# Order of work in a fused two-layer network: splits and comparison buffers in the experts' blocks, tile work of the wide attention in four pieces

### Which function is being tuned?

```python
x = x + narrow_attention(layernorm(x), ctx)      # 16 heads of 16
x = x + experts(layernorm(x))                    # top 2 of 8, silu(g) * u, width 176
x = x + wide_attention(layernorm(x), ctx)        # 16 heads of 128, RMS-normed q and k
x = x + ffn(layernorm(x))                        # ternary weights

# wide attention
q = rmsnorm((x @ Wq).reshape(B, Sq, H, D), gq)
k = rmsnorm((ctx @ Wk).reshape(B, Skv, H, D), gk)
v = (ctx @ Wv).reshape(B, Skv, H, D)
out = softmax(q k^T * scale) v @ Wo

# ternary weights, by groups of 64
scale = clip(mean(abs(w)), 1e-8);  w_ternary = clip(round(w / scale), -1, 1) * scale
```

### What does the change do?

In the experts' blocks, ScalarE's two splits of a round move ahead of its copy of the product. The comparison results `above` and `below` get two buffers each, used in turn, and VectorE's wait for GpSimd goes back by one piece. In the wide attention, the addition of the two expert rows is cut into two stages with a semaphore for each row transfer. The first addition, the second, the statistics and the normalisation stand in four successive units and ahead of the key normalisation in VectorE's list. All later stages on all engines lag by one unit more. The load of the context copy moves to the end of the sync engine's list, one tile later.

```diff
@@ experts
-        above = sb("above", [P, NG, ROWGROUP])
-        below = sb("below", [P, NG, ROWGROUP])
+        above = sb("above", [P, 2, NG, ROWGROUP])
+        below = sb("below", [P, 2, NG, ROWGROUP])
@@ scalar
+                    if r < SPLITS // 2:
+                        split_high(2 * r, 2 * r + 2)
                     if AHEAD + r < following.heads:
                         product_high(AHEAD + r)
-                    if r < SPLITS // 2:
-                        split_high(2 * r, 2 * r + 2)
@@ vector, compare_piece
-                    else:
-                        dve.wait_ge(ternary_made, t)
-                    dve.tensor_tensor(above[:], piece, bound[:, 0, groups, None].to_broadcast(full),
+                    elif t >= 2:
+                        dve.wait_ge(ternary_made, t - 1)
+                    dve.tensor_tensor(above[:, t % 2], piece, bound[:, 0, groups, None].to_broadcast(full),
@@ attention_wide, sync
-                pipeline(sp, TILES, 2, [(0, load), (1, store_mid), (3, store), (1, load_res)], 3)
+                pipeline(sp, TILES, 2, [(0, load), (1, store_mid), (3, store), (1, load_res), (1, load_cdup)], 3)
@@ tensor
-                pipeline(pe, UNITS, PER, [(7, project), (6, turn_x), (8, turn_keys), (9, scores), (10, turn_probs),
-                                          (8, turn_queries), (11, output), (10, mix)], 2)
+                pipeline(pe, UNITS, PER, [(8, project), (7, turn_x), (9, turn_keys), (10, scores), (11, turn_probs),
+                                          (9, turn_queries), (12, output), (11, mix)], 2)
@@ scalar
-                pipeline(act, UNITS, PER, [(7, square), (6, x_high), (8, copy_keys), (10, copy_probs),
-                                           (8, copy_queries), (10, y_high), (9, exps)], 2)
+                pipeline(act, UNITS, PER, [(8, square), (7, x_high), (9, copy_keys), (11, copy_probs),
+                                           (9, copy_queries), (11, y_high), (10, exps)], 2)
@@ vector
-                def add_experts(u):
+                def add_expert(i):
+                    def add(u):
...
+                        if i == 0:
+                            dve.wait_ge(x_in_t[s], 16 * (u.j + 1))
+                            dve.wait_ge(share_out, t + 1)
+                        else:
                             dve.wait_ge(first_added, t + 1)
+                        dve.wait_ge(rows_in[s][i], 16 * (u.j + 1))
...
-                pipeline(dve, UNITS, PER, [(7, sum_squares(KEY)), (6, x_low), (7, sum_squares(QUERY)),
-                                           (7, normalise(KEY)), (9, maxima), (7, normalise(QUERY)), (9, shift),
-                                           (5, layer_norm_apply), (4, add_experts), (4, layer_norm), (10, y_low), (9, sum_probs),
-                                           (11, add_residual)], 2)
+                pipeline(dve, UNITS, PER, [(8, sum_squares(KEY)), (7, x_low), (8, sum_squares(QUERY)),
+                                           (3, add_expert(0)), (4, add_expert(1)), (5, layer_norm), (6, layer_norm_apply),
+                                           (8, normalise(KEY)), (10, maxima), (8, normalise(QUERY)), (10, shift),
+                                           (11, y_low), (10, sum_probs), (12, add_residual)], 2)
@@ gpsimd
-                pipeline(pool, UNITS, PER, [(7, root), (5, split_ctx), (4, layer_norm_root), (9, scale_probs), (0, fetch)], 2)
+                pipeline(pool, UNITS, PER, [(8, root), (6, split_ctx), (5, layer_norm_root), (10, scale_probs), (0, fetch)], 2)
```

More of the change, by code:

```diff
@@ L1380, in compare_piece @@
                         dve.wait_ge(bound_made, 2)
-                    else:
-                        dve.wait_ge(ternary_made, t)
-                    dve.tensor_tensor(above[:], piece, bound[:, 0, groups, None].to_broadcast(full),
+                    elif t >= 2:
+                        dve.wait_ge(ternary_made, t - 1)
+                    dve.tensor_tensor(above[:, t % 2], piece, bound[:, 0, groups, None].to_broadcast(full),
                                       ALU.is_gt).then_inc(above_made, 1)
-                    dve.tensor_tensor(below[:], piece, bound[:, 1, groups, None].to_broadcast(full),
+                    dve.tensor_tensor(below[:, t % 2], piece, bound[:, 1, groups, None].to_broadcast(full),
                                       ALU.is_lt).then_inc(below_made, 1)
@@ L1464, in ternary_piece @@
                     pool.wait_ge(above_made, t + 1)
-                    pool.tensor_tensor(above[:], above[:], below[:], ALU.subtract).then_inc(sign_made, 1)
+                    pool.tensor_tensor(above[:, t % 2], above[:, t % 2], below[:, t % 2], ALU.subtract).then_inc(sign_made, 1)
                     pool.wait_ge(sign_made, t + 1)
                     pool.tensor_tensor(ternary[:, t * PIECE:(t + 1) * PIECE].rearrange("p (g n) -> p g n", n=ROWGROUP),
-                                       above[:], scale[:, t * NG:(t + 1) * NG, None].to_broadcast(full),
+                                       above[:, t % 2], scale[:, t * NG:(t + 1) * NG, None].to_broadcast(full),
                                        ALU.mult).then_inc(ternary_made, 1)
@@ L1620, in attention_wide @@
         stored = [sem(f"stored{i}") for i in range(2)]
-        rows_in = [sem(f"rows_in{i}") for i in range(2)]
+        rows_in = [[sem(f"rows_in{i}{k}") for k in range(2)] for i in range(2)]
         mid_stored = [sem(f"mid_stored{i}") for i in range(2)]
@@ L1660, in load, with load_cdup @@
                     sp.dma_start(ct[:, s, :], ctxt_v[:, bass.ds(t, 1), :].rearrange("p a n -> p (a n)")).then_inc(ct_in[s], 16)
+                def load_cdup(u):
+                    t, s = u.n, u.m
                     wait(sp, y_made, (t - 1) * NQ)
@@ L1868, in y_low @@
                     dve.tensor_tensor(y_by_bank(1), y_ps[:, :, 0:PAIRS, :], f32(y_by_bank(0)), ALU.subtract).then_inc(y_lo, 1)
-                def add_experts(u):
[L1871 to L1878, removed]
+                def add_expert(i):
+                    def add(u):
+                        t, s, q = tile_of(u)
+                        if q != 0:
+                            return
+                        if i == 0:
+                            dve.wait_ge(x_in_t[s], 16 * (u.j + 1))
+                            dve.wait_ge(share_out, t + 1)
+                        else:
                             dve.wait_ge(first_added, t + 1)
+                        dve.wait_ge(rows_in[s][i], 16 * (u.j + 1))
                         dve.scalar_tensor_tensor(out=xt[:, s, :], in0=rows[:, s, i, :], scalar=row_share[:, s, i:i + 1],
-                                                 in1=xt[:, s, :], op0=ALU.mult, op1=ALU.add).then_inc(added, 1)
+                                                 in1=xt[:, s, :], op0=ALU.mult,
+                                                 op1=ALU.add).then_inc((first_added, second_added)[i], 1)
+                    return add
                 def layer_norm(u):
@@ L1984, in fetch_rows @@
                     pool.indirect_dma_start(rows[:, s, i, :], None, ys[:, :],
-                                            bass.IndirectOffsetOnAxis(ap=row_slot[:, s, i:i + 1], axis=0)).then_inc(rows_in[s], 16)
+                                            bass.IndirectOffsetOnAxis(ap=row_slot[:, s, i:i + 1], axis=0)).then_inc(rows_in[s][i], 16)
                 pool.memset(squares[:], EPS).then_inc(made, 1)
-                pipeline(pool, UNITS, PER, [(7, root), (5, split_ctx), (4, layer_norm_root), (9, scale_probs), (0, fetch)], 2)
+                pipeline(pool, UNITS, PER, [(8, root), (6, split_ctx), (5, layer_norm_root), (10, scale_probs), (0, fetch)], 2)
 def ffn_ternary(nc, x_in, x_out, ternary, w1, w2, ident, minus_half):
```

### What did one profiled run look like?

One profiled execution on the slowest core, in us unless ns is written; L12 is line 12 of the kernel. 1 busy time (PEld: TensorE's weight loads), 2 busy tenths in 40 slices (PEclk: granted clock), 3 DMA queues, 4 the chain that ended last, 5 costly groups with the idle time before them and its releaser, 6 DMA issues. The chain is left out here.

```text
span 940.7 us, 20797 instructions
## 1 busy us (share of the span) xinstructions
PE 800.8 (85%) x6004; PEld 665.0 (71%) x6004; DVE 658.2 (70%) x1597; ACT 515.6 (55%) x1156; POOL 530.9 (56%) x763
## 2 busy tenths in 40 slices
PE   1678899874768999469999999999999999859997
PEld 1556776654747787347888888888888888747886
DVE  4488887744755677257877787877887877526884
ACT  2467677534545954225555555555555555416664
POOL 6479888733036789246556555556555555205663
PEclk9899999885569999779999999999999999989999
DMA  3711110007602333210111111110011111001221
GB/s 109 192 40 54 41 45 29 23 17 286 256 28 78 101 99 91 82 34 13 37 44 43 42 42 42 36 42 30 31 29 42 42 43 41 6 20 61 72 70 54
DMA packets 59294, 58.46 MB, mean 62 GB/s; under 512 B 14458, under 2 KB 55806, under 8 KB 58466
## 3 DMA queue, kind: packets, MB, share of 16 engines
q1 hardware_dynamic: 55826, 48.42, 16.3%
q0 software_dynamic: 3408, 9.31, 3.7%
HBM read 42.11 MB, written 15.60 MB: 61 GB/s over the span
## 5 line engine op out<-in xcount | busy, mean ns | idle before, releaser
L1940 POOL TENSOR_TENSOR w_rnorm<-w_ssq,minus_half 128x4 f32<-128x4 f32 x128 | 128.7, 1016 | 12.5 <-DVE w_ssq L1844 10.5
L1933 POOL TENSOR_TENSOR w_pn<-w_probs,w_rsums 128x256 f32<-128x256 f32 x64 | 39.2, 613 | 130.7 <-DVE w_rsums L1852 130.7
L1763 PE MATMUL w_o_ps<-w_weights,e_weights 128*128 128x256 f32 x768 | 107.9, 290 | 1.4 <-DVE e_weights L1868 1.4
L1714 PE MATMUL w_q_ps<-w_weights,w_xnt 128*128 128x512 f32 x384 | 102.3, 402 | 0.6 <-DVE w_qn L1860 0.6
L1763 PEld LDWEIGHTS w_o_ps<-w_weights,e_weights 128*128 128x128 f32 x768 | 96.4, 192 | 1.7 <-DVE e_weights L1868 1.7
L1844 DVE TENSOR_REDUCE w_ssq<-w_squares 128x4 f32<-128x516 f32 x128 | 86.3, 686 | 13.2 <-ACT w_squares L1791 10.2
L1714 PEld LDWEIGHTS w_q_ps<-w_weights,w_xnt 128*128 128x128 f32 x384 | 73.0, 192 | 20.2 <-DVE w_qn L1860 1.9
L1812 ACT CAST e_weights<-w_y_ps 128x512 fp32r<-128x512 f32 x64 | 37.7, 589 | 89.9 <-PE w_y_ps L1752 89.8
L1860 DVE TENSOR_TENSOR w_kn<-w_k_ps,w_rnorm 128x512 f32<-128x512 f32 x64 | 44.2, 691 | 51.7 <-POOL w_rnorm L1940 51.5
L666 POOL TENSOR_TENSOR n_kb<-n_kt,n_mask 128x512 f32<-128x512 f32 x64 | 64.8, 1043 | 5.3 <-ACT n_kt L512 5.3
L1448 POOL DMA_INDIRECT e_xb<-normed_scratch,e_source x39 | 40.8, 1046 | 46.6 <-DVE e_source L1328 35.0
(11 more groups left out here) (265 smaller groups left out, 2117.7 us busy)
## 6 DMA issues: line engine op xcount, KB each, us to landing
rows_scratch<-e_yb SPq DMA_DIRECT2D x39, 128.0 KB, 1.8
n_xt<-in_x_dram SPq DMA_DIRECT2D x16, 128.0 KB, 2.4
n_xres<-in_x_dram SPq DMA_DIRECT2D x16, 128.0 KB, 2.0
x_scratch<-n_xres SPq DMA_DIRECT2D x16, 128.0 KB, 1.7
w_weights_raw<-in_w_wo_dram SPq DMA_DIRECT2D x1, 2048.0 KB, 13.6
w_weights_raw<-in_w_wq_dram SPq DMA_DIRECT2D x1, 2048.0 KB, 13.5
normed_scratch<-ternary SPq DMA_DIRECT2D x4, 512.0 KB, 12.7
w_xt<-x_scratch SPq DMA_DIRECT2D x16, 128.0 KB, 2.1
```

Source lines behind the costliest of these rows:

```text
L1714: mm = pe.matmul(q_ps[:], xnt[:, a, k, :], wq[:, b, k, cols], start=(a + b + k == 0), stop=(b == 1 and k == DK - 1))
L1763: mm = pe.matmul(o_ps[:, 0:DIM], y[:, a, h, :], w.product(b, q * QUAD + h), start=(q + h + a + b == 0), stop=(q == NQ - 1 and h == QUAD - ...
L1940: pool.tensor_tensor(rnorm[:, i, :], ssq[:, i, :], minus_half[:].to_broadcast([P, QUAD]), ALU.pow).then_inc(rnorm_made, 1)
```

### How long did it take before?

| | before |
|---|---|
| time, median of 3 | 941.14 us |
| profiled execution: time | 942.49 us |
| profiled execution: span | 940.7 us |
| PE busy | 800.8 us (85%) |
| VectorE busy | 658.2 us (70%) |
| GpSimd busy | 530.9 us (56%) |
| ScalarE busy | 515.6 us (55%) |
| VectorE idle before the key normalisation (64 of them, released by GpSimd's norms) | 51.7 us |
| wide attention, GpSimd waits for VectorE's mean and variance (480 to 800 us, 12 times) | 36.3 us |
| span of the experts' blocks | about 265 to 389 us |
| span of the wide attention | about 393 to 820 us |

### What did the forecast say?

It took TensorE as the bound, with little idle time left to win in any of three stretches. The terms -2 - 1.5 - 2 + 0.7 = -4.8 us gave 936.3 us, with a range of 931.0 to 941.6 us.

### Did it help?

Change in run time: -0.57%.

The kernel took 936.79 us with the change (median of 5 runs, 932.61 to 939.98) against 941.14 us before (5 runs, 940.74 to 941.76). The ratio is 0.9943 with a 95% interval of 0.9922 to 0.9965. In a second comparison, with 12 runs of it beside 23 of the kernel before, the medians were 937.05 and 942.43 us and the ratio 0.9948 (0.9928 to 0.9969). So it is faster by about half a per cent. The profiled execution has a span of 936.8 us, against 940.7 us.

The account below looks back on a forecast made before the run.

Parts of the forecast that it names:

- Its size, forecast at -2 us: Wide attention: PE busy 13.21 of 13.35 us leaves 1%, at most some 4 us of about 400 us; counted as -2 us.
- the low half of the mixed values: Wide attention: the four pieces move from ahead of it into VectorE's wait for the norms, 0.8 us a unit; counted -2 us.
- The strongest way to a slower kernel: Wide attention: longest piece (0.75 us) overruns shortest gap (0.6 us), delaying key normalisation; 946.6 us; 0.10 for slower by over 0.2%.
- The fill: Wide attention's start: GpSimd's context split comes behind a 1.10 us row fetch, less 0.5 us for an early addition; +0.7 us.
- The comparison buffers: Experts' comparisons: second buffers remove VectorE's 9.8 us wait for ternary pieces, but PE waited only 4.2 us; -1.5 us.
- The splits: Experts' early rounds: two casts move into ScalarE's wait, 0.6 us a round, about a third reaching PE; -2 us over ten rounds.

### Why was the prediction right, and where it missed?

The forecast was 936.3 us with a range of 931.0 to 941.6 us, and the kernel took 936.79 us (937.05 us in a second comparison). The direction and the size of the whole came out as forecast, the size in part by luck. Two terms held, two missed, and one gain was not foreseen.

- **Main cause.** The wide attention's new order is the largest single source, with 1.8 to 2.0 us in its steady units. With that change alone the kernel took 940.32 us against 941.95 us, a ratio of 0.9977 (0.9957 to 0.9998). Its 48 steady units (of 64, a unit being four heads of a tile) took 306.3 us instead of 308.1 us. Before, VectorE did 1.8 us of tile work in one unit, ahead of the sums of the probabilities. GpSimd's product, which needs the sums, came late, and TensorE waited 0.5 us for it in five units between 440 and 800 us, 2.5 us in all. With the new order that wait is gone.
- **Its size, forecast at -2 us: held, in part by a choice.** The argument was that TensorE was 99% busy, so at most some 4 us could be won. That bound kept the term small and was sound: TensorE was idle for 4.7 us in the steady units before and for 2.2 us after. The 2 us below the bound were chosen and not worked out. The forecast also named the low half of the mixed values as what the tile work held up. TensorE's list from 440 to 800 us has no wait for it; what it waited for came behind it, the product with the sums.
- **It takes both halves.** With the tile work moved but uncut, the steady units took 306.8 us, but the start grew by 2.0 us, as a key projection waited 1.79 us there and the granted clock then fell to half, and the time was 942.52 us against 941.95 us. With the work cut but left at its old place, TensorE's wait was gone too, but its products were drawn out by 2.2 us. VectorE's query normalisation, which the next query products depend on, ended later in two of eight units (3.55 us into the unit instead of 3.2). That this is why was not tested by itself. The steady units took 307.9 us and the time was 941.54 us against 942.43 us, a ratio of 1.0002 (0.9975 to 1.0028). The strongest way to a slower kernel that was named, a piece that overruns the gap and delays the key normalisation, did show itself at the start of the uncut one. The cut pieces did not do it.
- **The fill, forecast at +0.7 us: mis-sized, nothing came that stands out.** The fill is the start of the wide attention, until its first units are through. The mechanism was there. GpSimd's context split came behind a row fetch of 1.24 us, and the first key projection began 16.4 to 16.6 us after the last output product of the experts in the three traces with the new order, and 15.8 to 16.5 us in three with the old. But the delay was given back: the fourth key projection came 4.70 us after the third instead of 6.03. The probabilities of unit 8 came 87.88 to 88.24 us after the last row copy with the new order, and 87.85 to 88.39 us with the old.
- **The comparison buffers, forecast at -1.5 us: right, with a part that was missing.** The buffers let VectorE compare a piece of the ternary weights while GpSimd works on the one before. With them alone the kernel took 940.75 us against 941.95 us, a ratio of 0.9992 (0.9971 to 1.0012), and the 16 rounds with comparisons took 41.6 us instead of 43.3 us, -1.7 us. The reason given was that TensorE had little idle time. What also capped it is that VectorE's two comparisons took 0.72 and 0.83 us beside GpSimd instead of 0.42 us each. Of a wait of 0.73 us, only 0.11 us a round came back, and VectorE was busy 14.71 of 15.00 us from 340 to 355 us.
- **The splits, forecast at -2 us: this step failed.** It took ScalarE's wait of 19.7 us for the layer products as a chain that could be shortened by 0.6 us a round, a third of it for TensorE. The wait came out 2.5 us shorter and the rounds took 3.38 us as before. With the splits alone the kernel took 942.87 us against 941.95 us, a ratio of 1.0010 (0.9987 to 1.0032), which leaves no room for 2 us. The early rounds are held by a loop that runs through the output product, the layer product, ScalarE's copy of it, VectorE's low half, the gate and the hidden rows. Each of these waits for the one before it, and the splits of the weights, which only ScalarE and GpSimd do there, stand beside them. ScalarE's idle time was a result of that loop, not a cause.
- **Not foreseen: the FFN, -0.6 to -0.7 us.** From the last residual of the wide attention to the end it took 106.63 to 106.83 us in the four kernels whose lags are longer by one unit, and 107.42 to 107.48 us in the four without that, with the same FFN code. This made up for part of the missing -2 us of the splits.
- **The sum came out near the forecast with the wrong parts, and that is luck.** The forecast of -4.8 us had -2 us of splits that didn't come, +0.7 us of fill that didn't come, and no FFN. The steps that held give 1.8 to 2.0 us and 1.6 to 1.7 us, and with the FFN the stretches that gained give 4.2 to 4.3 us. The medians differ by 4.35 us, and by 5.4 us in the second comparison. But outside the untouched first stretch the two traces of the changed kernel are shorter than the trace before by only 2.8 and 3.1 us, partly because the granted clock was at half for longer in short stretches. That first stretch alone varied by 4.8 us between traces.

### What carries over to other kernels?

Work of an engine that isn't the bottleneck is worth moving where it delays something that the bottleneck waits for, here the sums ahead of GpSimd's product. The place gave most of the gain here, and the cut into pieces that fit the gap made it larger and kept the start free of a loss. The end of a wait of the bottleneck isn't yet a gain: with the cut alone the wait went and the time stayed, as the products of other units grew by nearly as much. Before you count on an engine's wait, follow the loop of the round once around and see whether the work you move is on it: a wait that ends a loop stays as long as the loop does. A second buffer turns a wait into overlap, and where two engines read the same memory side by side the overlap can cost most of what the wait did, so look at the durations of the instructions after it and not at the waits alone.

### What did the runs show of the hardware that was not expected?

- **Comparisons beside GpSimd.** A 128x256 comparison on VectorE took 0.42 us with GpSimd idle on the ternary pieces, and 0.72 and 0.83 us while it worked on them. GpSimd's own second instruction went from 0.61 to 0.69 us in the median. The first comparison in the kernel after, with min, median and max in ns:

```profile
L1383 DVE TENSOR_TENSOR e_above<-ternary,e_bound x16: 415/717/723, 335.2 to 373.9; 128x256 f32<-128x256 f32 x16
```

- **The same loop at two paces.** The FFN's residual additions are 5.34 us apart in every steady tile with the longer lags. Without them every second distance is longer, 5.45 us (5.71 us the first time). The difference stands on VectorE, between the statistics and their aggregation: 0.26 to 0.27 us idle instead of 0.16 in every second tile, 0.52 us the first time. The eight traces fall into these two kinds, four and four. The first lines are of the kernel before, VectorE's timeline:

```profile
877.83 0.47 DVE L2196 SCALAR_TENSOR_TENSOR f_xres<-f_o_ps,f_rnorm,f_xres 128x256 f32<-128x256 f32 x1
...
880.10 0.18 DVE L2180 BATCH_NORM_AGGREGATE f_meanvar<-f_stats 128x2 f32<-128x6 f32 x1 [0.27 <-DVE f_stats L2176]
...
883.28 0.47 DVE L2196 SCALAR_TENSOR_TENSOR f_xres<-f_o_ps,f_rnorm,f_xres 128x256 f32<-128x256 f32 x1
```

and these of the kernel after:

```profile
874.28 0.47 DVE L2202 SCALAR_TENSOR_TENSOR f_xres<-f_o_ps,f_rnorm,f_xres 128x256 f32<-128x256 f32 x1
...
876.44 0.18 DVE L2186 BATCH_NORM_AGGREGATE f_meanvar<-f_stats 128x2 f32<-128x6 f32 x1 [0.16 <-DVE f_stats L2182]
...
879.63 0.47 DVE L2202 SCALAR_TENSOR_TENSOR f_xres<-f_o_ps,f_rnorm,f_xres 128x256 f32<-128x256 f32 x1
```

  The loop does two tiles a turn, so the extra 0.11 us comes once a turn. The kernels that have it execute 20797 instructions, the others 20819. What the earlier code changes for this loop was not tested, so the cause stays open. An effect of this kind could also be part of the steady units' gain. But the uncut kernel, which has the old instruction count, gained 1.3 us there, and the kernel that is only cut, with the new count, 0.2 us, so it can't be the main part.

- **The untouched stretch.** The first 280.49 to 285.25 us are the same code in all eight traces. Over its first 280 us the mean granted clock was 0.85 of full speed in the shortest, 0.82 in the longest, and 0.84 and 0.82 in the changed kernel's two traces of 280.70 and 282.81 us. That spread of 4.8 us is as large as the change's whole effect, which is why the stretches were compared one by one.
